# Attention outputs read out of PSUM by ScalarE, with the cross part as operands of its own

### Which function is being tuned?

```python
attn = softmax(einsum("bhid,bhjd->bhij", q, k) * scale)    # attention 0 with a mask
out = einsum("bhij,bhjd->bhid", attn, v)
out = out.transpose(0, 2, 1, 3).reshape(b, s, 192)
h = h + out @ w_out.T + b_out                              # 12 heads of 16
```

### What was edited?

ScalarE now reads the outputs from two adjacent PSUM banks at once: one activation writes the first column blocks of both channel blocks to `O_hi` (float16), one writes the cross blocks to `O_cross` (float16). VectorE's eight column sums in each half are gone, with `OS`; its two subtractions for each pair of tiles read the first column block from PSUM. The projection adds, for each tile, two matmuls of 192 columns that multiply the cross part by the high weights. The banks are released after the subtraction (`ot_ready`) instead of after the sums. `scores_sum` no longer waits for the former outputs, as `ST` and the new buffers do not overlap. The unread products ahead of the last projection fall from 7 to none in attention 0 and from 7 to 4 in attention 1; those ahead of the step `pt` stay. The declarations of the semaphores `cross_ready` (new) and `os_ready` (gone) are left out here.

```diff
@@ -164,7 +164,7 @@
                 f.add(("router1", 1))
             if a == 0 and (step, hf) == ("pj", 1):
                 norm("moe", (0, 1))
-            if (step, hf) in (("pt", 1), ("pj", 1)) or a == 1 and step == "qkv":
+            if (step, hf) == ("pt", 1) or (a, step, hf) == (1, "pj", 1) or a == 1 and step == "qkv":
                 busy((step, a, hf))
             if step == "qkv":
                 for s in SLOTS:
@@ -173,9 +173,12 @@
                 for g in range(4):
                     f.add(("va", a, hf, int(step[-1]), g), by="v_dve_ready" if g % 2 == 0 else "v_act_ready")
                 f.add(("vb", a, hf, int(step[-1])), by="v_act_ready")
+            elif step == "ot":
+                for i in range(4):
+                    f.add(("ot", a, hf, i), by="ot_ready", at=2 * (2 * a + hf) + i // 2 + 1)
             else:
-                for i in range(4 if step in ("st", "ot") else 2):
-                    f.add((step, a, hf, i), by={"st": "st_ready", "pt": "pt_ready", "ot": "os_ready"}.get(step))
+                for i in range(4 if step == "st" else 2):
+                    f.add((step, a, hf, i), by={"st": "st_ready", "pt": "pt_ready"}.get(step))
 
     attention(0)
     f.add(("router0", 0), bank=4)
@@ -320,6 +323,12 @@
         def bank(name):
             return PS[:, f.bank[name], :]
 
+        def output_banks(a, hf, pr):
+
+            b = f.bank["ot", a, hf, 2 * pr]
+            assert f.bank["ot", a, hf, 2 * pr + 1] == b + 1
+            return PS[:, b:b + 2, :].rearrange("p t (k l n) -> p t k l n", k=2, l=2)
+
 
         Z = T[:, 0:NT * C].rearrange("p (t n) -> p t n", t=NT)
         raw_w = T[:, 0:5760].rearrange("p (k s n) -> p k s n", k=6, s=5)
@@ -354,10 +363,10 @@
         pairs = {"QA": qv(0, 512), "KA": qv(512, 512), "VA": qv(1024, 512), "KVB": qv(1536, 512), "QB": qv(2048, 512)}
         pairs = {k: v.rearrange("p (l n) -> p l n", l=2) for k, v in pairs.items()}
         ST = Q[:, 2560:3328].rearrange("p (r k n) -> p r k n", r=2, k=3)
-        OS = Q[:, 2560:3584].rearrange("p (t k n) -> p t k n", t=4, k=2)
         SM = Q[:, 3584:4352].rearrange("p (r h j) -> p r h j", r=2, j=SEQ)
         PT = Q[:, 4352:5120].bitcast(F16).rearrange("p (l r k n) -> p l r k n", l=2, r=2, k=3)
         O_hi = Q[:, 5376:5888].bitcast(F16).rearrange("p (t k n) -> p t k n", t=4, k=2)
+        O_cross = [v.bitcast(F16).rearrange("p (t k n) -> p t k n", t=2, k=2) for v in (Q[:, 3328:3584], Q[:, 5120:5376])]
         O_lo = Q[:, 5888:6144].bitcast(F16).rearrange("p (t n) -> p t n", t=4)
         smx = sb("smx", [P, 2, 3, 2 * NH])
 
@@ -784,12 +793,12 @@
                             hn[0] += 1
                     elif step == "ot":
                         for pr in range(2):
-                            act.wait_ge(os_ready, 4 * (2 * a + hf) + 2 * pr + 2)
+                            filled(("ot", a, hf, 2 * pr + 1))
                             ts = slice(2 * pr, 2 * pr + 2)
-                            nc.scalar.activation(O_hi[:, ts, 0], OS[:, ts, 0], ACT.Copy).then_inc(act_step, 1)
-                            ast[0] += 1
-                            nc.scalar.activation(O_hi[0:CB, ts, 1], OS[0:CB, ts, 1], ACT.Copy).then_inc(hi_ready, 1)
+                            o = output_banks(a, hf, pr)
+                            nc.scalar.activation(O_hi[:, ts], o[:, :, :, 0], ACT.Copy).then_inc(hi_ready, 1)
                             hn[0] += 1
+                            nc.scalar.activation(O_cross[pr], o[:, :, :, 1], ACT.Copy).then_inc(cross_ready, 1)
                     spare((step, hf))
             x_high("attn0", (2,))
             mp = [0]
@@ -1166,8 +1175,6 @@
 
                 def scores_sum(hf):
 
-                    if 2 * a + hf:
-                        dve.wait_ge(ot_ready, 2 * (2 * a + hf))
                     for pr in range(2):
                         name = ("st", a, hf, 2 * pr)
                         filled(name)
@@ -1186,17 +1193,13 @@
 
                 def outputs_low(hf):
 
-                    for i in range(4):
-                        name = ("ot", a, hf, i)
-                        filled(name)
-                        b = bank(name)
-                        two_columns(OS[:, i, 0], b[:, 0:2 * P])
-                        two_columns(OS[0:CB, i, 1], b[0:CB, 2 * P:4 * P]).then_inc(os_ready, 1)
                     for pr in range(2):
                         next_high()
+                        dve.wait_ge(cross_ready, 2 * (2 * a + hf) + pr + 1)
                         sl = slice(2 * pr, 2 * pr + 2)
-                        V.tensor_tensor(O_lo[:, sl], OS[:, sl, 0], O_hi[:, sl, 0], ALU.subtract)
-                        V.tensor_tensor(O_hi[64:P, sl, 1], OS[0:CB, sl, 1], O_hi[0:CB, sl, 1],
+                        o = output_banks(a, hf, pr)
+                        V.tensor_tensor(O_lo[:, sl], o[:, :, 0, 0], O_hi[:, sl, 0], ALU.subtract)
+                        V.tensor_tensor(O_hi[64:P, sl, 1], o[0:CB, :, 1, 0], O_hi[0:CB, sl, 1],
                                         ALU.subtract).then_inc(ot_ready, 1)
 
                 def project(hf):
@@ -1662,9 +1665,12 @@
                     mm(o, w, x, False, False)
                 return mm(o, wb[:, 1, s], xb, False, True)
 
-            def by_tokens(o, ah, al, b, wa, wb, s, bias=None, start=True):
+            def by_tokens(o, ah, al, b, wa, wb, s, bias=None, start=True, cross=None):
 
                 mm(o, ah, wa[:, 0, s], start, False)
+                if cross is not None:
+                    mm(o, cross[:, 0], wa[:, 0, s], False, False)
+                    mm(o, cross[0:CB, 1], wb[0:CB, 0, s], False, False)
                 mm(o, al, wa[:, 0, s], False, False)
                 mm(o, ah, wa[:, 1, s], False, False)
                 mm(o, b, wb[:, 0, s], False, False)
@@ -1806,17 +1812,21 @@
                         name = ("pj", a, hf, pr)
                         free(name)
                         pe.wait_ge(ot_ready, 2 * (2 * a + hf) + pr + 1)
+                        pe.wait_ge(cross_ready, 2 * (2 * a + hf) + pr + 1)
                         for j in range(2):
                             t = 2 * pr + j
                             last = by_tokens(bank(name)[:, C * j:C * j + C], O_hi[:, t, 0], O_lo[:, t], O_hi[:, t, 1],
-                                             wa, wb, slice(c1, c1 + C), R_OUT if a == 0 else R_PJ)
+                                             wa, wb, slice(c1, c1 + C), R_OUT if a == 0 else R_PJ,
+                                             cross=O_cross[pr][:, j])
                         last.then_inc(psum_filled, 1)
 
                 for step, hf in ATTENTION_ORDER:
                     if (step, hf) in before:
                         before[step, hf]()
-                    if (step, hf) in (("pt", 1), ("pj", 1)):
-                        busy((step, a, hf), 7 if a == 0 or step == "pj" else 16)
+                    if (step, hf) == ("pt", 1):
+                        busy((step, a, hf), 7 if a == 0 else 16)
+                    if (a, step, hf) == (1, "pj", 1):
+                        busy((step, a, hf), 4)
                     if a == 1 and step == "qkv":
                         busy((step, a, hf), 13 if hf else 8)
                     if step == "qkv":
```

More of the change, by code:

```diff
@@ L444, in build @@
         pt_ready = sem("pt_ready")
-        os_ready = sem("os_ready")
+        cross_ready = sem("cross_ready")
         ot_ready = sem("ot_ready")
@@ L478, in build @@
                    "st_ready": st_ready, "v_dve_ready": v_dve_ready, "v_act_ready": v_act_ready, "pt_ready": pt_ready,
-                   "os_ready": os_ready, "ct_ready": ct_ready, "gelu_ready": gelu_ready, "left_gelu": left_gelu,
+                   "ot_ready": ot_ready, "ct_ready": ct_ready, "gelu_ready": gelu_ready, "left_gelu": left_gelu,
                    "kvr_ready": kvr_ready, "gap_read": gap_read, "ew_ready": ew_ready, "relu_ready": relu_ready, "tanh_ready": tanh_ready, "hw_ready": hw_ready}
```

### What did one profiled run look like?

The page is one execution under the profiler, slowest core; times in us unless marked ns, Lnnn a source line. Parts: engine busy times, 40 slices in busy tenths (PEclk is TensorE's granted clock), DMA queues, the critical chain, the costliest instruction groups (busy, mean ns, idle before and its releaser), DMA issues.

```text
span 435.4 us, 8860 instructions
## 1 busy us (share of the span) xinstructions
PE 381.2 (88%) x3561; PEld 260.7 (60%) x3561; DVE 362.3 (83%) x818; ACT 211.7 (49%) x362; POOL 109.9 (25%) x144
## 2 busy tenths in 40 slices
PE   3999999786986987999979999797999887797887
PEld 3999857585654564766844444244578436555855
DVE  3979698999878496898998999988998689867985
ACT  3586396466463764766623774001581122352351
POOL 2745209020510470335420176301101010000000
PEclk9999998899698998999998999999999998599996
DMA  7755000400710000000000000000000000000011
GB/s 263 306 171 231 1 2 3 165 2 2 275 84 2 0 2 1 2 2 1 2 0 2 0 1 0 0 2 0 2 2 2 0 1 3 2 0 2 3 38 38
DMA packets 4234, 17.51 MB, mean 40 GB/s; under 512 B 857, under 2 KB 1762, under 8 KB 3682
## 3 DMA queue, kind: packets, MB, share of 16 engines
q1 hardware_dynamic: 4194, 16.95, 10.5%
HBM read 16.16 MB, written 0.79 MB: 39 GB/s over the span
## 4 chain that ended last, share of the span: by engine, by line
DVE 48%; PE 35%; ACT 6%; issue 6%; POOL 2%; DMA 1%; SPq 0%; DVEq 0%; POOLq 0%; ACTq 0%
PE PS L1593 29%; DVE R L1130 7%; DVE R L1436 3%; DVE R L1438 3%; DVE Q L1120 2%; DVE Q L1165 2%; PE PS L1742 2%; DVE R L1016 2%; DVE R L1489 2%; POOL rstd L562 1%; DVE R L1161 1%; DMA T<-tok_w 1%; ACT Q L923 1%; DVE H L1375 1%; PE PS L1618 1%
## 5 line engine op out<-in xcount | busy, mean ns | idle before, releaser
L559 POOL TENSOR_SCALAR ve<-mv 128x2 f32<-128x2 f32 (+1 forms) x36 | 10.4, 290 | 127.6 <-DVE mv L1036 104.2
L1593 PE MATMUL PS<-X_hi,R 128*128 128x512 f16 x144 | 39.7, 381 | 2.2 <-ACT Q L831 1.4
L1593 PE MATMUL PS<-early_a 128*128 128x512 f16 x159 | 40.5, 409 | 0.0
L1593 PE MATMUL PS<-m,Q 128*128 128x192 f16 x384 | 35.2, 250 | 2.9 <-DVE X_hi L1087 2.9
L1593 PEld LDWEIGHTS PS<-m,Q 128*128 128x128 f16 x384 | 32.5, 99 | 8.6 <-issue 4.9
L1593 PE MATMUL PS<-Q,R 64*64 64x32 f16 (+11 forms) x1024 | 30.6, 193 | 6.6 <-DVE Q L1185 4.1
L1593 PEld LDWEIGHTS PS<-Q,R 64*64 64x64 f16 (+1 forms) x1024 | 29.6, 110 | 8.9 <-issue 5.7
L1593 PE MATMUL PS<-R,K 128*128 128x512 f32 x66 | 31.7, 598 | 3.1 <-DVE R L1478 3.1
L1375 DVE SCALAR_TENSOR_TENSOR H<-PS,gat,H 128x192 f32<-128x192 f32 x64 | 23.1, 411 | 12.2 <-PE PS L1593 12.1
L1130 DVE TENSOR_SCALAR R<-Q,K 128x1024 f16<-128x1024 f16 x80 | 32.5, 478 | 0.3
L1593 PE MATMUL PS<-X_hi,late_a 128*128 128x512 f16 (+1 forms) x72 | 26.5, 389 | 4.1 <-DVE R L1568 1.8
(11 more groups left out here) (240 smaller groups left out, 927.1 us busy)
## 6 DMA issues: line engine op xcount, KB each, us to landing
R<-tok_x SPq DMA_DIRECT2D x8, 480.0 KB, 4.1
T<-tok_w SPq DMA_DIRECT2D x6, 480.0 KB, 7.0
R<-late SPq DMA_DIRECT2D x1, 2632.0 KB, 8.9
T<-moe SPq DMA_DIRECT2D x1, 2304.0 KB, 8.4
T<-moe SPq DMA_DIRECT2D x1, 1728.0 KB, 8.1
R<-full SPq DMA_DIRECT2D x1, 1152.0 KB, 11.3
R<-early SPq DMA_DIRECT2D x1, 776.0 KB, 10.1
out<-H SPq DMA_DIRECT2D x4, 192.0 KB, 1.9
```

The costliest lines, as they stand in the source:

```text
L559: nc.gpsimd.tensor_scalar(ve[:, t:t + w], mv[:, t:t + w, 1], EPS, None, ALU.add).then_inc(pool_step, 1)
L1593: return T_.matmul(o, w, x, start=start, stop=stop, skip_group_check=True)
```

### How long did it take before?

| | |
|---|---|
| time of the profiled execution | 437.15 us |
| its span | 435.4 us |
| mean granted TensorE clock | 0.945 of full speed |
| TensorE busy | 381.2 us (88%) |
| VectorE busy | 362.3 us (83%) |
| ScalarE busy | 211.7 us (49%) |
| share of the chain that ended last | VectorE 48%, TensorE 35%, ScalarE 6% |

### Did it help?

New time over old: 0.9889, so faster.

The changed kernel took 433.69 us (median of 4 runs, 432.83 to 434.67) against 439.56 us (4 runs, 438.91 to 440.03) for the kernel before. The ratio is 0.9889, with a 95% interval from 0.9846 to 0.9933: 1.1% faster, or 4.9 us of 439.56, with 2.9 and 6.8 at the ends of the interval. The two medians themselves lie 5.9 us apart, a ratio of 0.9866, which is inside the same interval.

The account below looks back on a forecast made before the run. VectorE was taken to bound the chain around the outputs, with TensorE's longer projection binding after the change. Gains of 1.8 + 1.2 + 1.8 + 0 = 4.8 us gave 434.6 us, range 432.3 to 438.0.

Parts of the forecast that it names:

- First halves: First half of attentions 0 and 1: TensorE's longer projection makes VectorE wait for turned scores; 1.8 us gained of 2.65, each.
- The price of the added matmuls: Projection in each half attention: eight more matmuls of 192 columns, 0.083 us apart at full clock, 0.66 us in all.
- Second half of attention 0: Up to the router: earlier low parts and seven unread products gone let the projection start near 115.1 and bind; gain 1.2 us.
- the better case: Second half of attention 0: clock comes back near 117.5 us, so the projection's 32 matmuls take 3.8 us.
- the other case: Second half of attention 0: half clock lasts, so the projection's 32 matmuls take 5.1 us.
- The end: Last half of attention 1: fewer unread products offset by 32 matmuls instead of 24; 0.3 us gained to 0.6 lost, say none.
- Two premises: All four half attentions: VectorE works without a gap around the outputs; ScalarE's two longer copies finish while VectorE spreads keys.
- The way to the other side: Past the attention: fewer unread products keep TensorE at half clock into the experts, giving 441 us; chance of slower 0.06.

### Why was the prediction right in the total and wrong in its terms?

The prediction gave 434.6 us, 4.8 us faster. The kernel took 433.69 us against 439.56, and the ratio of 0.9889 (0.9846 to 0.9933) is 4.9 us. The times given below for a half attention are taken between the same two instructions in each kernel, around the outputs and the projection, from one profiled execution of each.

**The main cause is VectorE's time.** The change takes eight column sums out of each half attention, 2.65 us of the engine that the chain runs through. The changed kernel with sums of the same length given back to VectorE took 441.45 us, 0.75% more than the kernel before (interval 0.42% to 1.09%), with everything else of the change in it. Part of that is more than the sums had cost in the old kernel: in the second half of attention 0 TensorE then stood idle for 2.30 us ahead of the projection and ran it at half clock. The clean place is the first half of attention 1, where every kernel had the full clock: 18.31 us before, 18.27 with the sums given back, 16.88 in the changed kernel, and 15.66 in the changed kernel without its added matmuls, which leaves out the cross parts. That last gain is 2.65 us, all that the sums had cost there. That kernel took 427.96 us, a ratio of 0.9747 (0.9706 to 0.9787).

**First halves, 1.8 us predicted for each.** The step said that TensorE, with its longer projection, would bind and leave part of the 2.65 us unused. That was right: VectorE waits for the turned scores in the changed kernel, 0.76 us in attention 0 and 0.85 in attention 1, and did not wait there before. In attention 1 the gain was 1.43 us (18.31 to 16.88). In attention 0 it was -0.18 us in the profiled execution (18.08 to 18.26). There the granted clock was low for longer, from just after 80 us until past 86, and the 256 matmuls ahead of the projection, which the prediction had ending where they did before, took 10.37 us instead of 9.27. With the unread products (matmuls whose results nobody reads) put back ahead of the last projection of each attention, which lie behind this stretch and leave it untouched, another execution had the clock back sooner; these matmuls took 9.18 us and the stretch 17.07, a gain of 1.01. The view by windows of the changed kernel, and then of that one:

```profile
84.00:86.00 2.00, 2.00 (x44) 1.98 (x41) 2.00 (x6) 1.08 (x2) 0.00 (x0) 0.50 0.00 0
86.00:88.00 2.00, 2.00 (x53) 1.96 (x52) 0.95 (x3) 0.20 (x1) 0.00 (x0) 0.68 0.03 8
```

```profile
84.00:86.00 2.00, 2.00 (x60) 1.95 (x58) 2.00 (x7) 1.09 (x2) 0.00 (x0) 0.85 0.00 0
86.00:88.00 2.00, 2.00 (x70) 1.95 (x70) 1.17 (x5) 1.20 (x3) 0.00 (x0) 1.00 0.03 8
```

The third number from the end is the granted clock: 0.50 is the 1.2 GHz level, 1.00 the 2.4 GHz level. The prediction had taken the end of TensorE's work in this stretch as given and no account of the clock in it.

**The price of the added matmuls, 0.66 us for each half.** This is the term that was mis-sized. It was worked out as eight times the spacing of 0.083 us. Measured at full clock, a tile of the projection went from 0.51 to 0.88 us, so four tiles cost 1.48 us, 0.82 more than put down. Taken from the 1.8 us of the first half of attention 0, that leaves 0.98, and the execution whose clock came back sooner gained 1.01. One of the two added operands has 64 rows among operands of 128, and that alone is 0.21 us for each tile: with a 128-row operand in its place, and so without the cross part of the last 64 channels, a tile took 0.67 us and the kernel 429.12 us, a ratio of 0.9783 (0.9738 to 0.9829). The pause is 0.21 us for going there and back at full clock, 0.22 at half. The Trainium skill, page "TensorEngine Tiling (Array Packing)", section "Key Properties", says that changing the tiling mode drains TensorE. The trace agrees with it in so far as the weight load and the matmuls pause on both sides of the 64-row operand; that the pause is such a drain is not shown.

In attention 1 this error met another. With the 128-row operand, which cost what the prediction had put down, the first half gained 2.28 us (18.31 to 16.03) and not 1.8: carried over from attention 0, the 1.8 was too small there at its own price, and the two errors partly cancelled.

**Second half of attention 0, 1.2 us predicted.** The step had the projection's 32 matmuls bind, for 5.1 us if TensorE's clock stayed at half speed and for 3.8 if it came back near 117.5 us. Up to the router's first matmul the gain was 0.69 us (21.01 to 20.32). The mechanism came as told: the low parts of the next input came early, and the projection bound. The clock came back at 118 us, near the better case (0.50 until then, 1.00 after), but the projection took 5.24 us (113.80 to 119.04). A tile takes 1.50 us at half clock where eight matmuls were counted as 1.28, and the projection started at 113.80 instead of 115.1, so that more of it lay at half clock. That 5.24 is near the 5.1 of the other case is chance. The changed kernel by windows (the granted clock again third from the end):

```profile
116.00:118.00 2.00, 2.00 (x13) 1.44 (x13) 0.84 (x2) 0.00 (x0) 0.00 (x0) 0.50 0.92 394
118.00:120.00 2.00, 1.79 (x36) 1.46 (x34) 0.65 (x2) 0.00 (x0) 0.00 (x0) 1.00 1.06 446
```

**The unread products.** With the seven put back ahead of the projection, it started 1.76 us later but at full clock, and the router started at the same time, in an execution that had come to this half 0.99 us sooner. So this half took 21.31 us, and the last one 17.31: 0.99 and 0.78 us more than in the changed kernel, and a little more than in the kernel before (21.01 and 17.12). In these executions the second halves gained only because the unread products went too. The prediction counted both together and did not price them apart. Timed, the kernel with the products put back took 434.29 us, a ratio of 0.9922 (0.9888 to 0.9957), so most of the gain does not need their removal.

**The end, no gain predicted.** It was 0.59 us (17.12 to 16.53), above the 0.3 that the prediction allowed at best. It had counted all 32 matmuls at half clock; the clock came back 1.3 us behind the projection's start.

**Two premises that did not hold everywhere.** The prediction had VectorE working without a gap around the outputs in all four halves, and ScalarE's two copies finished while VectorE still spreads keys. In the last half VectorE waited for TensorE already before the change, 0.52 and 0.47 us. And VectorE waits for the copies in the changed kernel, 2.02 us in the first half of attention 0 and 1.75 and 0.80 us in the last half; the copies had themselves waited for TensorE. The kernel before, and then the changed one, at the end:

```profile
424.44 1.41 DVE L1165 TENSOR_REDUCE Q<-PS 128x128 f32<-128x256 f32 x4 [0.52 <-PE PS L1593]
```

```profile
421.92 0.42 DVE L1201 TENSOR_TENSOR Q<-PS,Q 128x256 f16<-128x256 f32 x1 [1.75 <-ACT Q L801]
```

In both places TensorE still had other matmuls to work through when the subtractions were done, so the projection was not held up: in attention 0 they end at 89.84 and the projection starts at 91.55; in the last half the first pair ends at 422.78 and the projection starts at 423.92, behind the unread products.

**The total.** In the profiled executions the four half attentions give 2.53 us, about half of the 4.8 predicted for them; 1.9 us more of the spans' 4.4 (435.4 to 431.0) lie outside. Of that, 1.24 us was there already at the instruction where the first of them is taken to start (81.70 us before, 80.46 after), ahead of every changed instruction. The kernel before had a granted clock of 0.66 from 65 to 70 us, and the changed one 1.00. The view by windows of the kernel before, and of the changed one:

```profile
65.00:70.00 5.00, 4.07 (x68) 3.82 (x64) 4.17 (x9) 3.73 (x6) 3.99 (x4) 0.66 0.01 3
```

```profile
65.00:70.00 5.00, 4.19 (x88) 4.04 (x89) 4.93 (x10) 4.77 (x7) 4.17 (x4) 1.00 0.02 3
```

This is no effect of the change. Of the other four profiled executions, all with the same code there, two had 1.00 and two 0.50 and 0.66, and that instruction lay at 80.46 to 80.66 us in the three with 1.00 and at 81.70 to 82.00 in the three with less. The Trainium skill, page "TensorE: Matmul & The Clock Gate", Part 1, says that the number of matmuls at the slow level differs from run to run of the same kernel; the traces here agree. The timed runs average over it, the profiled pair does not. So the agreement of 4.8 with 4.9 is in part luck: the terms measured in one pair of executions are smaller, and what makes up the rest of the timed 4.9 is not settled beyond the interval of 2.9 to 6.8.

**The way to the other side**, a clock that stays at half speed into the experts, did not come: the granted clock from 118 to 122 us is 1.00 in the changed kernel.

**What stays open.** The unread products are worth 0.33% at the middles, with overlapping intervals, and the kernel before was not run with fewer of them. What the new way from PSUM is worth was seen only where VectorE binds, as 0.04 us. Of the 4.6 us that the 128-row operand brought, the sixteen pauses explain 3.4; how much of the rest is the clock's was not tried.

### What carries over to other kernels?

Work taken off the engine that binds is worth its full time only until the next engine binds. In the first half of attention 1, 2.65 us of VectorE's time became 1.43, and without the replacement work on TensorE it was 2.65. Price an added matmul from a row of the same shape between neighbours of the same shape, and look at the weight operand's rows: one of 64 among 128s cost 0.21 us in waiting and 0.08 in work. Where filler work lies ahead of real work, count both ways before the filler is taken out: here the projection took 3.48 us at full clock behind seven unread products and 5.24 without them, and the filler itself had taken 2.75.

### What did the hardware show that was not expected?

A 192-column matmul with a 64-row weight operand between 128-row ones holds TensorE for 0.29 us at full clock (a tile of 0.88 us against 0.67, with 0.08 for the matmul itself), where one of 128 rows holds it for 0.08. ScalarE's activation of 128x512 float32 from PSUM took 0.60 us, and that of 128x256 from SBUF 0.42, so one activation over both channel blocks cost it little: ScalarE's busy time rose by 2.9 us, to 214.6. And the same code, ahead of the change, ran 65 to 70 us at a granted clock of 1.00, 0.66 or 0.50 in different executions, and the next instruction compared lay over 1 us later where it was below 1.00.
